# Low parts of the half-precision pairs: from GpSimd and a second ScalarE scaling to fused VectorE operations

**Profile.** One profiled execution on the slowest core, in us unless ns is written; L12 is line 12 of the kernel. 1 busy time (PEld: TensorE's weight loads), 2 busy tenths in 40 slices (PEclk: granted clock), 3 DMA queues, 4 the chain that ended last, 5 costly groups with the idle time before them and its releaser, 6 DMA issues.

```text
span 549.2 us, 26192 instructions
## 1 busy us (share of the span) xinstructions
PE 451.2 (82%) x12018; PEld 253.7 (46%) x12018; DVE 435.3 (79%) x564; ACT 325.4 (59%) x494; POOL 147.7 (27%) x214
## 2 busy tenths in 40 slices
PE   0106749998999799989998999899997999899950
PEld 0105225553655355545654555445653565355520
DVE  3899175898889969896989798979899798634871
ACT  0473218953897269845994489438972698345520
POOL 7276003340245005410524052402440054100000
PEclk9999979998999899989999999989998999999975
DMA  7004910270177207740586047802872072307006
GB/s 170 6 0 104 214 37 5 79 194 8 40 190 181 67 5 170 181 121 4 134 190 151 4 99 186 189 3 52 202 171 53 5 156 66 97 4 156 4 1 153
DMA packets 25789, 52.89 MB, mean 96 GB/s; under 512 B 8432, under 2 KB 11856, under 8 KB 25680
## 3 DMA queue, kind: packets, MB, share of 16 engines
q1 hardware_dynamic: 23552, 46.71, 36.3%
q0 software_dynamic: 1792, 4.33, 3.2%
q10 hardware_dynamic: 336, 0.19, 0.1%
HBM read 17.08 MB, written 16.78 MB: 62 GB/s over the span
## 4 chain that ended last, share of the span: by engine, by line
PE 45%; SPq 18%; ACT 15%; DVE 9%; DMA 6%; issue 4%; DVEq 0%; ACTq 0%
PE scores L1075 25%; SPq L346 15%; PE bank L1075 8%; ACT quer L649 5%; DMA stack<-staged 4%; ACT probs L630 3%; PE scores L1103 3%; PE group L1165 3%; PE group L1136 3%; DMA x_all<-in_x 2%; SPq L452 2%; ACT values L641 1%; ACT highs L624 1%; DVE inv_sum L974 1%; SPq L446 1%
## 5 line engine op out<-in xcount | busy, mean ns | idle before, releaser
L1075 PE MATMUL scores<-stack,w_conv 64*32 64x512 f16 x4608 | 147.2, 409 | 20.3 <-DMA stack<-staged 20.1
L1075 PEld LDWEIGHTS scores<-stack,w_conv 64*32 64x32 f16 x4608 | 70.8, 98 | 101.5 <-issue 51.2
L371 POOL TENSOR_TENSOR staged<-low_low,staged 128x256 f16<-128x256 f32 x32 | 28.0, 875 | 316.6 <-ACT sums L554 316.6
L630 ACT ACTIVATE probs<-scores,t_unit 128x1024 f32<-128x1024 f32 x64 | 71.1, 1110 | 36.3 <-PE scores L1103 35.9
L371 POOL TENSOR_TENSOR staged<-sums,staged 128x256 f16<-128x256 f32 x96 | 81.4, 873 | 0.0
L1103 PE MATMUL scores<-quer,q_unit 32*64 32x256 f32 x1024 | 69.9, 387 | 1.8 <-ACT quer L649 1.8
L1075 PE MATMUL bank<-stack,w_conv 64*32 64x512 f16 (+1 forms) x2736 | 68.8, 346 | 0.7 <-issue 0.7
L974 DVE RECIPROCAL inv_sum<-group 128x256 f32<-128x256 f32 x32 | 56.1, 1754 | 15.4 <-PE group L1124 15.4
L1075 PEld LDWEIGHTS bank<-stack,w_conv 64*32 64x32 f16 x2736 | 58.4, 92 | 13.7 <-issue 9.2
L748 DVE BATCH_NORM_STATS2 bn<-x_all 128x6 f32<-128x512 f32 x64 | 39.0, 679 | 20.6 <-DMA x_all<-in_x 20.6
L1103 PEld LDWEIGHTS scores<-quer,q_unit 32*64 32x64 f32 x1024 | 32.6, 131 | 37.5 <-issue 23.8
(11 more groups left out here) (127 smaller groups left out, 635.5 us busy)
## 6 DMA issues: line engine op xcount, KB each, us to landing
x_all<-in_x SPq DMA_DIRECT2D x128, 128.0 KB, 3.5
out<-x_all SPq DMA_DIRECT2D x128, 128.0 KB, 2.7
stack<-staged SPq DMA_DIRECT2D x72, 132.0 KB
stack<-staged POOLq DMA_DIRECT2D x24, 132.0 KB
stack<-staged SPq DMA_DIRECT2D x24, 99.0 KB
stack<-staged SPq DMA_DIRECT2D x24, 33.0 KB
stack<-staged POOLq DMA_DIRECT2D x8, 99.0 KB
stack<-staged POOLq DMA_DIRECT2D x8, 33.0 KB
```

Of the source, the lines that this page charges most:

```text
L371: last = pool.tensor_tensor(low[:, band], whole, high[:, band], ALU.subtract)
L630: nc.scalar.activation(probs[:, u % 2], scores[u % 2][:, :, :, :], ACT.Exp, scale=t_unit[:, :]).then_inc(exped, 1)
L1075: last = nc.tensor.matmul(bank[BANK_OF[name]][C * t:C * t + C, at:at + HW * rows], w_conv[2 * C * half:2 * C * half + 2 * C, split, pair, ...
```

**Old kernel.**

| what | value |
|---|---|
| profiled execution | 550.96 us, span 549.2 us |
| TensorE busy | 451.2 us (82%) |
| VectorE busy | 435.3 us (79%) |
| ScalarE busy | 325.4 us (59%) |
| GpSimd busy | 147.7 us (27%) |
| chain that ended last, by engine | PE 45%, SyncE queue 18%, ACT 15%, DVE 9%, DMA 6% |
| GpSimd subtractions of `low_parts` (line 371) | 32 x 875 ns and 96 x 873 ns, 109.4 us |
| VectorE `att` product of 128x256 elements (line 979) | 425 ns each |
| VectorE eviction of a 128x512 convolution tile (line 781) | 744 and 745 ns each, 32 in all |
| TensorE's granted clock in four steady stretches of 57 to 58 us | 0.97 each |

**Task.**

```python
ll, lh, hl, hh = _dwt_haar(_gn(x))
filt = relu(conv(relu(conv(cat[lh, hl], w_high1, groups=2, pad=1)), w_high2))
v_inp = conv(conv(ll, w_qkv), w_dwconv, groups=3*C, pad=1)[:, 2*C:]
v = v_inp * filt + v_inp
q = window_partition(roll(ll, (-4, -4)))          # 8x8 windows, 4 heads
qn = q / max(norm(q), 1e-12)
attn = softmax((qn @ qn.T + bias) * temperature)
out = conv(roll(window_reverse(v @ attn.T), (4, 4)), w_proj)
yh = relu(conv(cat[lh, hl, hh], w_highout, groups=3, pad=1))
return x + _idwt_haar(out, *yh.split(3))
```

**Change tried.**

`scale_bands` and its semaphore `scaled` are gone, and the bands stay raw. `low_parts` runs on VectorE: one subtraction for the low band and three fused multiply-subtract operations for the others, 128x256 elements each. It is put between the other VectorE work: chunks 0 and 1 around the band split of chunk 2, chunks 2 and 3 in the attention groups 1 and 2. Both evictions of the `hh` tile go from VectorE to ScalarE. GpSimd keeps its setup and its five DMA issues for each image.

```diff
@@ GpSimd @@
-            def low_parts(img, chunks=range(CH)):
-                for c in chunks:
-                    pool.wait_ge(scaled, CH * img.i + (c + 1))
...
-                    for band, whole in ((BAND_LL, low_low_rows[:, rows, :]), (BAND_LH, low_high),
-                                        (BAND_HL, pair[:, 0]), (BAND_HH, pair[:, 1])):
-                        last = pool.tensor_tensor(low[:, band], whole, high[:, band], ALU.subtract)
-                    last.then_inc(lowed, 1)
...
-            low_parts(FIRST)
...
-                    low_parts(nxt)
@@ ScalarE @@
-            def scale_bands(img, c):
-                act.wait_ge(normed, CH * img.i + (c + 1))
-                nc.scalar.activation(sums[:, c, 1], sums[:, c, 1], ACT.Copy, scale=scale[:, :])
-                _, _, pair = bands_of(c)
-                nc.scalar.activation(pair[:, 0], pair[:, 0], ACT.Copy, scale=scale[:, :]).then_inc(scaled, 1)
...
-                scale_bands(img, c)
...
+                need(act, lowed, CH * img.i)
...
+                need(act, merge_step, 4 * img.i)
                 value(0)
+                high(2, 0)
                 hidden(0)
...
                 filt(0)
+                high(2, 1)
...
-                    scale_bands(nxt, 2)
...
-                if nxt is not None:
-                    scale_bands(nxt, 3)
@@ VectorE @@
+            def low_parts(img, c):
+                dve.wait_ge(normed, CH * img.i + (c + 1))
+                rows = slice(CR * c, CR * c + CR)
+                high, low = staged_rows[:, 0, :, rows, 2:PITCH], staged_rows[:, 1, :, rows, 2:PITCH]
+                _, low_high, pair = bands_of(c)
+                nc.vector.tensor_tensor(low[:, BAND_LL], low_low_rows[:, rows, :], high[:, BAND_LL], ALU.subtract)
+                for band, whole in ((BAND_LH, low_high), (BAND_HL, pair[:, 0]), (BAND_HH, pair[:, 1])):
+                    last = nc.vector.scalar_tensor_tensor(out=low[:, band], in0=whole, scalar=scale[:, :],
+                                                          in1=high[:, band], op0=ALU.mult, op1=ALU.subtract)
+                last.then_inc(lowed, 1)
...
             dwt(FIRST, range(3, CH))
+            for c in range(CH):
+                low_parts(FIRST, c)
...
-                take_high(img, 2, 0)
...
-                take_high(img, 2, 1)
                 gate_values(img, 0)
                 if nxt is not None:
+                    low_parts(nxt, 0)
                     dwt(nxt, range(2, 3))
+                    low_parts(nxt, 1)
                 gate_values(img, 1)
...
                 for g in range(GROUPS):
+                    if nxt is not None and g == 1:
+                        low_parts(nxt, 2)
+                    if nxt is not None and g == 2:
+                        low_parts(nxt, 3)
                     merge_high(img, g)
                     normalise_group(img, prev, g)
```

More of the change, by code:

```diff
@@ L244, in build @@
         inverted = sem("inverted")
-        scaled = sem("scaled")
         filled_low = sem("filled_low")
@@ L360, in then @@
                 pool.wait_ge(cleared, step[0])
-            def low_parts(img, chunks=range(CH)):
-                for c in chunks:
-                    pool.wait_ge(scaled, CH * img.i + (c + 1))
-                    rows = slice(CR * c, CR * c + CR)
-                    high, low = staged_rows[:, 0, :, rows, 2:PITCH], staged_rows[:, 1, :, rows, 2:PITCH]
-                    _, low_high, pair = bands_of(c)
-                    for band, whole in ((BAND_LL, low_low_rows[:, rows, :]), (BAND_LH, low_high),
-                                        (BAND_HL, pair[:, 0]), (BAND_HH, pair[:, 1])):
-                        last = pool.tensor_tensor(low[:, band], whole, high[:, band], ALU.subtract)
-                    last.then_inc(lowed, 1)
             def fill_low(img, prev):
@@ L699, in step_image @@
                 filt(1)
-                need(act, merge_step, 4 * img.i)
                 high(0, 0)
@@ L914, in merge_high @@
                 if part == 0:
-                    for name in ("lh_0", "hl_0", "lh_1", "hl_1"):
+                    for name in ("hh_1", "lh_0", "hl_0", "lh_1", "hl_1"):
                         wait_evicted(dve, img, name)
```

**Effect.** Change in run time: +1.4%.

The kernel after takes 558.38 us (median of 20 runs, 552.17 to 561.04), the kernel before 552.86 us beside it (20 runs). The ratio is 1.0141, 95% interval 1.0111 to 1.0170: slower by 1.4%, where 0.7% faster was forecast. The ratio compares the fast runs of the two kernels alone, while the two medians over all runs lie 1.0% apart. The profiled executions have spans of 549.2 us (before) and 555.4 us (after).

The account below looks back on a forecast made before the run. The prediction took each steady image as bounded at its seam by TensorE's wait for the copies into the convolution input. From 552.8 us it took 2 us over seven images and 1.5 us in the prologue: about 549 us, range 540 to 562.

Parts of the forecast that it names:

- What bounds an image: Seam of each steady image: TensorE, done with attention, waits 2.55 us until the copies into the convolution input land.
- When the low parts end: Attention phase: the last chunk's low parts, queued on VectorE behind reciprocals and a merge, end near 351.1 us instead of 348.4.
- What that costs: Seam: the later low parts give back about 0.4 us, leaving 0.3 us won an image, 2 us over seven images.
- The 0.7 us kept from the dropped scaling: Path to the last chunk's high parts: chunk 2's second scaling, 1.2 us, goes; about 0.7 us of it is kept.
- VectorE's relief from GpSimd: Ahead of attention: six VectorE operations and two gates, no longer slowed beside GpSimd, shed some 2.5 us.
- one eviction of 0.75 us: Ahead of attention: VectorE sheds this eviction, against the 3.3 us of work it takes on.
- Attention began nearly on time: Ahead of attention: VectorE's added and shed work nearly balance, so the values come about on time.
- the way to the other side that I named: VectorE's slowdown is not GpSimd's; values and last low parts some 2 us late an image, near 567 us; slower by over 2%: 0.14.
- The prologue: Before the first convolution: the same relief against 6.6 us of low parts on VectorE, 1.5 us off.

**Why the prediction was wrong.**

I forecast 549 us and 0.7% faster; it measured 558.38 us, 1.4% slower. The time lies in the range of 540 to 562 us, and within the 2% to which I gave 0.69, but that is no merit of the working: the sign was wrong, and the range was wide against the loss.

**The main cause.** The change makes the last low parts of an image on VectorE, behind a merge of 4.48 us and a reciprocal, so they are ready 51.1 us after the start of the image's convolutions instead of 48.4. TensorE cannot start the next image until the copies of these low parts have landed, and its gap there grew from 2.5 to 3.7 us an image. With the same VectorE work put so that the low parts are ready at 44.6 us, the kernel took 547.25 us (ratio to before 0.9928 against 1.0141 for the change). With them put off to 53.7 us it took 570.76 us. The kernel before, with GpSimd held back so that its last low parts came at 53.0 us, took 569.80 us; there TensorE's other work also ended 0.7 us later.

**What bounds an image** was right: I had put it at the wait of TensorE for the copies into the convolution input. TensorE finished its other work at 55.6 us in both kernels.

**When the low parts end** was right: I put it at 351.1 us in the trace of before, 51.0 us after the image's start, and it measured 51.1.

**What that costs was the step that failed.** I said that the late low parts give back about 0.4 of the 0.7 us won by the dropped scaling, because I compared them only with the moment when SyncE would be through ten of its fifteen copies. That made an image 0.3 us shorter; it became 1.2 us longer. Five more copies of low parts wait for the same event on GpSimd's queue, as the kernel's code shows, and I left them out of the sum. They had been issued by 52.1 us, with 3.7 us to spare before SyncE's last; after the change they were issued by 56.1 us, level with SyncE's last at 56.0. Their last packet ended at 58.1 us instead of 55.2, and that of SyncE's copies at 58.0 instead of 57.3, though its last copy was issued only 0.2 us later. The convolutions started at 59.2 us, 3.2 us behind the last SyncE issue instead of 2.2. In two of the six steady seams (a seam is the stretch between one image's attention and the next image's convolutions) SyncE's copies landed last. There SyncE's last five issues, which now run beside GpSimd's five, took 5.2 and 5.3 us instead of 4.7 and 3.8; the rest of the loss there came with its row, which began 1.9 and 1.1 us later.

A small GpSimd addition ahead of its first copy grew from 1.00 to 2.19 us in each steady image. Without it the kernel took 555.23 us (ratio to before 1.0049), with GpSimd's copies issued 1.6 us earlier, SyncE's last 0.6 us later and the profiled image only 0.1 us shorter. So with the low parts as late as before, issuing GpSimd's copies earlier hardly shortened the profiled image; what part of the loss over all runs is the addition's stays open. Later still, lateness is passed on for three quarters: 2.5 us more cost 1.9 us an image.

**The 0.7 us kept from the dropped scaling** did not arrive either. The high parts were made 0.5 us earlier (43.52 to 43.05), but SyncE issued its first copy 0.35 us later (43.63 to 43.98). In the fifth image its queue was still issuing loads of another image until 344.24 us, when the high parts had been ready for 2.6 us. To make the data earlier is worth nothing while the issuing queue is busy. In that image the queue's stores ahead of the loads had already taken 12.14 us instead of 9.41; why they did stays open.

```profile
335.73 8.51 SPq L437 DMA_DIRECT2D x_all<-in_x  x14
...
340.92 0.71 ACT L532 ACTIVATE staged<-sums,scale 128x512 f16<-128x512 f32 x1
...
344.33 12.27 SPq L345 DMA_DIRECT2D stack<-staged  x15
```

The row of ScalarE ends at 341.63 us, and the copies begin at 344.33.

**VectorE's relief from GpSimd** was right, and somewhat larger: I had said that some VectorE operations run slower beside GpSimd's subtractions, and would give back 2.5 us an image. These are the groups after:

```profile
L780 DVE TENSOR_TENSOR sums<-x_all 128x512 f32<-128x512 f32 x32 | 22.8, 711 | 0.0
L779 DVE TENSOR_TENSOR sums<-x_all 128x512 f32<-128x512 f32 x32 | 22.4, 700 | 0.1
...
L943 DVE SCALAR_TENSOR_TENSOR gate<-gate,v_in 128x512 f32<-128x512 f32 x16 | 10.9, 684 | 6.7 <-ACT gate L602 6.7
```

The first two fell from 904 ns, the last from 1011 ns. With the other two steps of the band split (734 and 786 ns, now 692 each) that is 4 x 0.53 + 2 x 0.33 = 2.8 us an image. I also counted one eviction of 0.75 us as moved away from VectorE ahead of attention; the diff moves two (32 were on VectorE before, 16 after). Attention began nearly on time, as forecast (35.3 us before, 35.6 after), and the way to the other side that I named, a slowdown that GpSimd does not cause, did not happen.

The Trainium skill, page "SBUF — State Buffer", section "Who interferes with whom", says that a VectorE instruction with two SBUF inputs contends with a GpSimd instruction that reads SBUF, and that the order of issue decides which of them blocks. The trace agrees for the small addition: it took 2.18 to 2.20 us in each of the seven seams of the kernel after, beside a merge, and 0.19 us beside the reciprocal, which reads PSUM, with the low parts early. In the fifth image it began 0.23 us behind the merge and ended at 352.06 us, with the second of the merge's two operations (352.01).

**The prologue**, the work ahead of the first convolution, was right in sign: 1.5 us forecast, 2.7 us measured. The first image then took 0.7 us longer (66.0 to 66.7).

**TensorE's clock**, which the sum left out, was lower for longer behind a long wait. The granted clock in stretches of 4 us about the restart of the convolutions, before (start at 300.09) and after (at 358.77):

```profile
300.00:304.00 4.00, 3.91 (x96) 0.64 0.02 4
304.00:308.00 4.00, 4.00 (x94) 0.93 0.02 4
```

```profile
359.00:363.00 4.00, 4.00 (x81) 0.50 0.02 6
363.00:367.00 4.00, 4.00 (x88) 0.87 0.00 0
```

The columns are the stretch, its length, TensorE's busy time (instructions), the granted clock and the DMA share. After a gap of 2.5 us before the change the clock ran at its lower level (1.2 GHz of 2.4) for part of the first stretch; after this gap of 4.8 us for the whole of it and longer, and the first 144 matmuls took 6.69 us instead of 5.81 (6.02 instead of 5.81 in the mean of six images). It is no part of what a steady image lost, as TensorE was done with its other work at 55.6 us in both kernels. At the start of the last image the granted clock was 1.00 before and 0.60 after; whether the 1.07 us lost there come from that was not tested.

**What to carry to other kernels.**

When work moves to another engine, list everything that waits for its end, on every queue, and give each its own chain to the common end: the branch with slack before can end last after, and even where it does not, its transfers run beside the others' last ones. Work whose output feeds the seam between two stages goes ahead of work that nobody waits for: here the place in VectorE's order was worth about 2% (547.25 us against 558.38), more than the change itself. And data that is ready early gains nothing while the queue that must send it is still busy with other transfers.

**What was not expected of the hardware.**

- A GpSimd addition of one element per partition took 0.19 us beside a VectorE reciprocal from PSUM and 2.18 us where it started with a VectorE merge in SBUF of two operations in 2.36 us. In the kernel before, held back into such a merge, GpSimd's four subtractions took 4.3 us instead of 2.6.
- With the low parts early, TensorE's clock stayed at its upper level through the gaps of the steady images, though one of them lasted 3.3 us, longer than the 2.5 us after which it fell before the change. In the kernel after it stayed up behind a gap of 2.4 us (granted clock 1.00 in the next 4 us), while before the change it fell behind one of 2.0 us (0.59). The profile of the kernel with the low parts early, about the restart at 352.78 us:

```profile
349.00:352.70 3.70, 0.47 (x2) 1.00 0.63 149
352.70:356.70 4.00, 3.92 (x144) 1.00 0.02 6
```

  The first 144 matmuls took 4.16 us there. What keeps the clock up stays open; no run was made for it. Its gain did not shorten the path to attention (35.5 us after the start, 35.6 in the kernel after), where TensorE then waited for VectorE's statistics (seven waits of 26.4 us in all, two of 22.0 us in the kernel after); VectorE's longer attention phase ends 3 us later than before the change (last attention product at 60.1 us instead of 57.1).
- Copies took longer from issue to use when both queues issued at the end of the seam. The convolutions started 2.2 us behind SyncE's last issue before the change, 3.2 us with it, 2.6 us without the small addition and 2.0 us with the low parts early. Over the last 4 us ahead of the convolutions that follow the fifth image the DMA engines were busy to 0.71 and then 0.30 before the change (two halves of 2 us), and to 0.97 and 0.42 with it. How much of the gap is SyncE's own row of fifteen copies, and how much is two queues sharing the DMA engines, was not separated by a run.
